# A gated quantised matmul and a feed-forward layer on one core: the front of the kernel loaded, shared out and ordered in another way

## The chip, the cores and the metric

The kernel runs on one core of a Trainium2 chip. The metric is the device time of one execution in microseconds (us). TensorE is called PE, its weight loads PEld, VectorE DVE, ScalarE ACT, GpSimd POOL, SyncE SP.

## What is computed

```python
# x: 2 x 512 x 1024, ctx: 2 x 1024 x 1024, W: 1024 x 1024, all float32
q1 = fake_quant(layernorm(x), x1_scale, x1_zp)      # round to 0..255, minus zero point, times scale
q2 = fake_quant(ctx, x2_scale, x2_zp)
x = x + tanh(g_xattn) * (q1 @ q2)                   # "y" in the kernel
x = x + tanh(g_ffn) * (layernorm(x) @ (W * s).T + bias)
```

## The kernel before

The 2 x 512 rows of x are eight tiles of 128 rows (t = 0 to 7; tiles 0 to 3 are batch 0). The contraction over 1024 is cut into eight blocks k of 128. Everything is written out by hand: each engine runs its own list in program order and waits on semaphores, and all loads go through SP's queue in the order in which they are issued. One load of x, ctx or W is 128 x 1024 float32, 512 KB.

For one tile of x: DVE makes mean and variance (`x_statistics`, L460 to L470), POOL the scale and shift (`x_root`, L281, L285), then `quantise_x` writes unsigned bytes, on ACT (L386) for tiles 1 and 3 and on DVE (L479) for tiles 0 and 2. PE transposes the bytes in pairs (`transpose_x`, L693, four instructions into `spare_bank`), and `keep_xT` takes the zero point off and writes the stationary operand `aT` (ACT, L395, or DVE, L484). A block of ctx is quantised (`quantise_ctx`, ACT L381 or DVE L488) and centred to bfloat16 (`centre_ctx`, POOL L301 or DVE L493). One *step* (t, k) of the first product is two matmuls of 512 columns (`attention_step`, L711).

In batch 0 the steps follow the arrival of the blocks of ctx (`first_attention(tiles, steps)`). Before block 7 is there, PE has work on 18 steps: tile 0 with k = 0 to 6, tile 1 with k = 0 to 5, tile 2 with k = 0 to 4. 16 steps follow it. Among the early steps stand 28, 40 and 20 filler matmuls (`fill`, L707) that multiply the identity by itself, after 72 such transposes at the very start (L781).

When the eight steps of a tile are done, DVE adds the product to x (`add_attention`, L499) and makes statistics of y (L509, L512, L503), POOL scale and shift (`y_root`, L290, L293), ACT normalises (`normalise`, L402; tile 0 in two halves), PE transposes (`transpose_y`, L702, eight instructions; tile 0's halves each wait for their half of `norm`), ACT writes the high fp16 part (`keep_high`, L409 for the halves of tile 0, L412), DVE the low part (`keep_low`, L520, L524), and PE multiplies both with the weights in fp16 (`first_ffn` and `ffn`, L728, 32 matmuls a tile, 16 with each part; `last_ffn`, L773). The weights are cast by ACT (L391) or POOL (L306), as `ACT_W` and `POOL_W` say. `first_ffn` works in halves of k: high part k = 0 to 3, low part k = 0 to 3, the transposes of tile 1, then k = 4 to 7. DVE adds the result (`add_ffn`, L532; the last tile in three parts, L540).

PE's list between the last block of ctx and `first_ffn` ends so:

```python
first_attention((0,), (7,))
transpose_x(3)
first_attention((1,), range(6, KT))
first_attention((2,), range(5, KT))
xT_kept(3)
pe.wait_ge(y_ready, 1)
first_attention((3,), range(6))
pe.wait_ge(y_ready, 2)
transpose_y(0)
first_attention((3,), range(6, KT))
```

Of the kernel before, what the change touches and what calls it, by code (L numbers as in the profile page):

```python
# [5 lines left out]
def gated_quant_matmul_ffn_kernel(nc, x, ctx_kv, w_t, bias, params, out):  # L6
# [19 lines left out]
    EPS = 1e-5  # L26
    PAIR = 2
    PAIRS = KT // PAIR
    ACT_W = (0, 2, 5, 6)
    POOL_W = (1, 3, 4, 7)  # L30
    ACT_CTX0, DVE_CTX0 = (1, 2, 3, 4, 5, 6, 7), (0,)
    POOL_CENTRED0, DVE_CENTRED0 = (0, 1, 3, 4), (2, 5, 6, 7)
    ACT_X, DVE_X = (1, 3, 4, 5, 6, 7), (0, 2)
    ACT_XT, DVE_XT = (0, 1, 3, 4, 5), (2, 6, 7)
    LATE_BIAS = TPB
    SLOTS = 4
    WARM = 72
# [27 lines left out]
    with stack:  # L65
# [6 lines left out]
        def sem(name):  # L72
            return stack.enter_context(nc.semaphore(name))
# [90 lines left out]

        x_stats_ready, x_mv_ready, x_var_ready = sem("x_stats_ready"), sem("x_mv_ready"), sem("x_var_ready")
        x_alpha_ready, x_nmean_ready, x_delta_ready = sem("x_alpha_ready"), sem("x_nmean_ready"), sem("x_delta_ready")
        x_u8_dve, x_u8_act, xT_ready = sem("x_u8_dve"), sem("x_u8_act"), sem("xT_ready")
        aT_act, aT_dve = sem("aT_act"), sem("aT_dve")

        ctx_u8_dve = sem("ctx_u8_dve")  # L170
# [30 lines left out]
        def _(sp):  # L201
            def load_x(t):
                sp.dma_start(y[:, t, :], x_rows[t]).then_inc(x_in[t], 16)  # L203

            def load_ctx(b, k):
                if b == 1:
                    if k in ACT_CTX0:
                        sp.wait_ge(ctx_u8_ready, u8_count(0, k))
                    else:
                        sp.wait_ge(ctx_u8_dve, DVE_CTX0.index(k) + 1)  # L210
                sp.dma_start(ctx_raw[:, k, :], ctx_rows[b, k // PAIR, k % PAIR]).then_inc(ctx_in[k], 16)  # L211

            load_x(0)
            load_ctx(0, 0)
            load_x(1)
            load_ctx(0, 1)
            load_x(2)
            load_ctx(0, 2)
            load_ctx(0, 3)
            load_x(3)  # L220
            for k in range(KH, KT):
                load_ctx(0, k)
            for k in range(KT):
                sp.dma_start(w_raw[:, k, :], w_rows[k]).then_inc(w_in[k], 16)
# [34 lines left out]
        def _(pool):  # L259
# [19 lines left out]
            def x_root(t):  # L279
                pool.wait_ge(x_var_ready, t + 1)  # L280
                nc.gpsimd.tensor_tensor(x_alpha[:, t:t + 1], x_var[:, t:t + 1], neg_half[:, :],  # L281
                                        ALU.pow).then_inc(x_alpha_ready, 1)
                pool.wait_ge(x_alpha_ready, t + 1)
                pool.wait_ge(x_nmean_ready, t + 1)
                nc.gpsimd.tensor_scalar(x_delta[:, t:t + 1], x_nmean[:, t:t + 1], x_alpha[:, t:t + 1], zero1, ALU.mult,  # L285
                                        ALU.add).then_inc(x_delta_ready, 1)
# [9 lines left out]
            def centre_ctx(b, k):  # L296
                if b == 1 or k in ACT_CTX0:
                    pool.wait_ge(ctx_u8_ready, u8_count(b, k))
                else:
                    pool.wait_ge(ctx_u8_dve, DVE_CTX0.index(k) + 1)  # L300
                nc.gpsimd.tensor_scalar(ctx_q[:, k, :], ctx_u8[:, k, :], nzero2[:, :], 1.0, ALU.add,  # L301
                                        ALU.mult).then_inc(ctx_q_pool, 1)
# [19 lines left out]

            x_root(0)
            pool.wait_ge(quant_ready, 3)
            centre_ctx(0, 0)
            x_root(1)
            centre_ctx(0, 1)
            x_root(2)
            centre_ctx(0, 3)
            centre_ctx(0, 4)  # L330
            x_root(3)
            cast_w(1)
            y_root(0)
            cast_w(3)
            y_root(1)
            cast_w(4)
            cast_w(7)
            y_root(2)
            y_root(3)
# [29 lines left out]
        def _(act):  # L369
# [14 lines left out]
            def quantise_x(t):  # L384
                act.wait_ge(x_delta_ready, t + 1)
                nc.scalar.activation(x_u8[:, t, :], y[:, t, :], ACT.Identity, bias=x_delta[:, t:t + 1],  # L386
                                     scale=x_alpha[:, t:t + 1]).then_inc(x_u8_act, 1)

            def cast_w(k):
                act.wait_ge(w_in[k], 16)  # L390
                nc.scalar.copy(w16[:, k, :], w_raw[:, k, :]).then_inc(w16_act, 1)  # L391
# [20 lines left out]
                    nc.scalar.copy(n_hi[:, t % SLOTS, :, :].rearrange("p k m -> p (k m)"), yT_banks(t)[:, :]).then_inc(hi_ready, 1)  # L412

            act.wait_ge(quant_ready, 3)
            keep_xT(0)
            quantise_ctx(0, 1)
            quantise_x(1)
            quantise_ctx(0, 2)
            keep_xT(1)
            for k in range(3, KT):  # L420
                quantise_ctx(0, k)
            quantise_x(3)
            keep_xT(3)
            cast_w(0)
            cast_w(2)
            normalise(0)
            keep_high(0)
            cast_w(5)
            normalise(1)
            cast_w(6)  # L430
            keep_high(1)
# [25 lines left out]
        def _(dve):  # L457
# [16 lines left out]
                    x_half_statistics(t, h)  # L474
                x_moments(t)

            def quantise_x(t):
                dve.wait_ge(x_delta_ready, t + 1)
                nc.vector.tensor_scalar(x_u8[:, t, :], y[:, t, :], x_alpha[:, t:t + 1], x_delta[:, t:t + 1], ALU.mult,  # L479
                                        ALU.add).then_inc(x_u8_dve, 1)  # L480

            def keep_xT(t):
                dve.wait_ge(xT_ready, bank_T_count(t))
                nc.vector.tensor_scalar(aT_pairs(t), bytes_T(t), zero1, None, ALU.subtract).then_inc(aT_dve, 1)  # L484
# [4 lines left out]
                                        ALU.add).then_inc(ctx_u8_dve, 1)  # L489

            def centre_ctx(k):
                dve.wait_ge(ctx_u8_ready, u8_count(0, k))
                nc.vector.tensor_scalar(ctx_q[:, k, :], ctx_u8[:, k, :], zero2, None, ALU.subtract).then_inc(ctx_q_dve, 1)  # L493

            def add_attention(t):
# [53 lines left out]
            def check_w(k):  # L549
# [4 lines left out]
                if k > 1:  # L554
# [2 lines left out]
                                               op0=ALU.mult, op1=ALU.not_equal,  # L557
                                               accum_out=inexact[:, k:k + 1]).then_inc(w_checked, 1)

            dve.wait_ge(params_in, 16)  # L560
            nc.vector.tensor_tensor(scale1_sq[:, :], scale1, scale1, ALU.mult).then_inc(par_chain, 1)
            nc.vector.reciprocal(inv2[:, :], scale2).then_inc(quant_ready, 1)
            nc.vector.tensor_scalar(nzero2[:, :], zero2, -1.0, None, ALU.mult).then_inc(quant_ready, 1)
            nc.vector.tensor_scalar(nzero1[:, :], zero1, -1.0, None, ALU.mult).then_inc(quant_ready, 1)
            x_half_statistics(0, 0)
            x_half_statistics(0, 1)
            x_moments(0)
            quantise_x(0)
            quantise_ctx(0)
            x_statistics(1)  # L570
            x_statistics(2)
            quantise_x(2)
            centre_ctx(2)
            keep_xT(2)
            x_statistics(3)
            centre_ctx(5)
            centre_ctx(6)
            centre_ctx(7)
            add_attention(0)
# [4 lines left out]
            keep_low(0)  # L584
            y_statistics(2)
            add_attention(3)
            y_statistics(3)
            keep_low(1)
            add_ffn(0)
            x_statistics(4)  # L590
            x_statistics(5)
# [91 lines left out]
        @block.tensor  # L683
        def _(pe):
            def transpose_x(t):
                if t in DVE_X:
                    pe.wait_ge(x_u8_dve, DVE_X.index(t) + 1)
                else:
                    pe.wait_ge(x_u8_act, ACT_X.index(t) + 1)
                pairs = x_u8[:, t, :].bitcast(bf16)  # L690
                for j in range(PAIRS):
                    cols = slice(j * P, (j + 1) * P)
                    last = nc.tensor.transpose(pairs_T(t)[:, cols], pairs[:, cols], ident_bf[:, :])  # L693
                last.then_inc(xT_ready, 1)

            def transpose_y(t):
                bank = yT_banks(t)
                for h in range(NH):
                    pe.wait_ge(norm_ready, h + 1 if t == 0 else norm_count(t))
                    for k in range(h * KH, (h + 1) * KH):  # L700
                        cols = slice(k * P, (k + 1) * P)
                        last = nc.tensor.transpose(bank[:, cols], norm[:, t % 2, cols], ident[:, :])  # L702
                    last.then_inc(yT_ready, 1)

            def fill(n):
                for _ in range(n):
                    nc.tensor.matmul(ffn_bank[:, 0:P], ident_bf[:, :], ident_bf[:, :], start=True, stop=True)  # L707

            def attention_step(bank, t, k):
                for h in range(NH):  # L710
# [81 lines left out]
                    pe.wait_ge(aT_dve, DVE_XT.index(t) + 1)  # L792

            transpose_x(0)
            fill(28)
            xT_kept(0)
            ctx_ready(0)
            first_attention((0,), (0,))
            fill(40)
            ctx_ready(1)  # L800
            first_attention((0,), (1,))
            transpose_x(1)
            fill(20)
            transpose_x(2)
            xT_kept(1)
            first_attention((1,), range(2))
            ctx_ready(2)
            first_attention((0, 1), (2,))
            xT_kept(2)
            first_attention((2,), range(3))  # L810
            ctx_ready(3)
            first_attention((0, 1, 2), (3,))
            ctx_ready(4)
            first_attention((0, 1, 2), (4,))
            ctx_ready(5)
            first_attention((0, 1), (5,))
            ctx_ready(6)
            first_attention((0,), (6,))
            ctx_ready(7)
            first_attention((0,), (7,))  # L820
            transpose_x(3)
# [1 line left out]
            first_attention((2,), range(5, KT))  # L823
            xT_kept(3)
            pe.wait_ge(y_ready, 1)
            first_attention((3,), range(6))
            pe.wait_ge(y_ready, 2)
            transpose_y(0)
            first_attention((3,), range(6, KT))

            def transpose_behind(t):
                pe.wait_ge(lo_ready, t + 1)
# [87 lines left out]
```

## Time and profile before

| | us |
|---|---|
| median of 3 runs (lowest, highest) | 112.3 (111.96, 112.43) |
| the profiled execution's own time | 112.2 |
| its span | 110.4 |
| PE busy | 103.4 (94%) |
| DVE, POOL, ACT busy | 79.6, 56.0, 52.7 |

The span runs from the first to the last recorded instruction; 1.8 us of the execution's own time lie outside it. Busy time of PE counts a matmul up to its modelled end, so neighbours overlap in it; the distance between starts is the pace.

### The profile page before, as it was taken

What the parts mean: (1) busy time and instruction counts of PE and PEld (TensorE: products, weight loads), DVE (VectorE), ACT (ScalarE), POOL (GpSimd) and SP (SyncE); (2) the same over time, 40 slices, a digit from 0 to 9 for tenths busy, and PEclk for the clock granted to TensorE, in tenths of its full rate; (3) what the DMA queues carried; (4) which work ended last, traced back from release to release, by engine and by line L of the source; (5) the groups of instructions that cost most, each with busy time, mean ns of one, the idle gap of its engine ahead of it and who ended that gap; (6) DMA issues with size and microseconds to landing.
All of it is one profiled execution on the core that took longest, in us unless ns stands there. A gap on an engine that the chain in (4) does not pass through costs nothing.

```text
span 110.4 us, 1745 instructions
## 1 busy us (share of the span) xinstructions
PE 103.4 (94%) x653; PEld 58.4 (53%) x658; DVE 79.6 (72%) x132; ACT 52.7 (48%) x50; POOL 56.0 (51%) x69
## 2 busy tenths in 40 slices
PE   2988999979899999999999999999999999999990
PEld 2977874434446446446446444464464554544670
DVE  0359688368898988992526628889879999999221
ACT  4006798877794682999997000435352030030000
POOL 3234919231593207988999980222089999000000
PEclk9999999999999999999999999999999999999999
DMA  1999999999999999500043144000000310040431
GB/s 47 325 372 423 417 410 405 413 410 408 408 414 408 405 408 408 200 3 3 0 190 135 61 190 190 0 0 3 0 0 6 150 40 0 0 190 0 190 142 56
DMA packets 6345, 21.62 MB, mean 196 GB/s; under 512 B 832, under 2 KB 1088, under 8 KB 6336
## 3 DMA queue, kind: packets, MB, share of 16 engines
q1 hardware_dynamic: 6192, 21.50, 49.5%
q8 instruction: 5, 0.08, 0.3%
q14 instruction: 4, 0.03, 0.1%
q10 hardware_dynamic: 144, 0.00, 0.1%
HBM read 17.31 MB, written 4.19 MB: 195 GB/s over the span
## 4 chain that ended last, share of the span: by engine, by line
PE 72%; DMA 13%; SPq 5%; DVE 3%; ACT 2%; issue 2%; POOL 1%; DVEq 0%
PE spare_bank L728 25%; PE ffn_bank L728 19%; DMA ctx_raw<-ctx_kv 13%; PE yT_bank L702 5%; PE ffn_bank L773 5%; PE att_bank L711 4%; SPq L211 3%; PE spare_bank L711 3%; PE ffn_bank L711 3%; PE yT_bank L711 3%; SPq L203 2%; PE yT_bank L773 2%; PE att_bank L702 2%; DVE y L499 1%; ACT ctx_u L381 1%
## 5 line engine op out<-in xcount | busy, mean ns | idle before, releaser
L314 POOL TENSOR_TENSOR y<-y,bias_g 128x1024 f32<-128x1024 f32 x8 | 21.6, 2721 | 0.2 <-DVE y L532 0.2
L381 ACT ACTIVATE ctx_u<-ctx_raw,par,inv 128x1024 uint8<-128x1024 f32 x15 | 18.1, 1230 | 1.0 <-DMA ctx_raw<-ctx_kv 0.9
L402 ACT ACTIVATE norm<-y,y_beta,y_alpha 128x1024 f32<-128x1024 f32 (+1 forms) x9 | 10.2, 1144 | 15.0 <-POOL y_beta L293 12.8
L301 POOL TENSOR_SCALAR ctx_q<-ctx_u,nzero 128x1024 bf16<-128x1024 uint8 x12 | 13.4, 1122 | 5.0 <-ACT ctx_u L381 3.2
L728 PE MATMUL spare_bank<-w,n_lo 128*128 128x512 f16 x64 | 14.6, 379 | 0.0
L728 PE MATMUL spare_bank<-w,n_hi 128*128 128x512 f16 x64 | 14.6, 379 | 0.0
L556 DVE SCALAR_TENSOR_TENSOR w_differs<-w,w_raw 128x1024 uint8<-128x1024 f16 x8 | 14.2, 1789 | 0.0
L290 POOL TENSOR_TENSOR y_alpha<-y_var,neg_half 128x1 f32<-128x1 f32 x8 | 4.4, 550 | 18.7 <-DVE y_var L503 18.7
L711 PE MATMUL att_bank<-ctx_q,aT 128*128 128x512 bf16 x45 | 11.7, 379 | 0.9 <-DVE ctx_q L493 0.6
L509 DVE BATCH_NORM_STATS2 y_stats<-y 128x6 f32<-128x512 f32 x16 | 10.3, 685 | 1.0
L728 PE MATMUL ffn_bank<-w,n_lo 128*128 128x512 f16 x48 | 10.8, 379 | 0.0
L728 PE MATMUL ffn_bank<-w,n_hi 128*128 128x512 f16 x48 | 10.8, 379 | 0.0
L460 DVE BATCH_NORM_STATS2 x_stats<-y 128x6 f32<-128x512 f32 x16 | 10.2, 680 | 0.0
L728 PEld LDWEIGHTS spare_bank<-w,n_hi 128*128 128x128 f16 x64 | 6.3, 98 | 7.3
L728 PEld LDWEIGHTS spare_bank<-w,n_lo 128*128 128x128 f16 x64 | 6.3, 98 | 6.9
L412 ACT CAST n_hi<-yT_bank 128x1024 f16<-128x1024 f32 x5 | 5.0, 1008 | 9.6 <-PE yT_bank L702 9.6
L711 PE MATMUL yT_bank<-ctx_q,aT 128*128 128x512 bf16 x31 | 7.8, 379 | 0.1
L524 DVE TENSOR_TENSOR n_lo<-yT_bank,n_hi 128x1024 f16<-128x1024 f32 x5 | 6.1, 1219 | 2.5 <-ACT n_hi L412 2.5
L386 ACT ACTIVATE x_u<-y,x_delta,x_alpha 128x1024 uint8<-128x1024 f32 x6 | 7.4, 1232 | 0.7 <-POOL x_delta L285 0.7
L711 PEld LDWEIGHTS att_bank<-ctx_q,aT 128*128 128x128 bf16 x48 | 4.5, 97 | 6.1 <-DVE ctx_q L493 1.3
L728 PEld LDWEIGHTS ffn_bank<-w,n_hi 128*128 128x128 f16 x48 | 4.7, 98 | 5.7
L781 PE MATMUL spare_bank<-ident_bf 128*128 128x128 bf16 x72 | 5.8, 259 | 2.0 <-POOL ident_bf L267 2.0
(79 smaller groups left out, 153.0 us busy)
## 6 DMA issues: line engine op xcount, KB each, us to landing
ctx_raw<-ctx_kv SPq DMA_DIRECT2D x16, 512.0 KB, 14.7
y<-x SPq DMA_DIRECT2D x8, 512.0 KB, 13.0
w_raw<-w_t SPq DMA_DIRECT2D x8, 512.0 KB, 16.6
out<-y SPq DMA_DIRECT2D x7, 512.0 KB, 2.6
bias_g<-bias SPq DMA_DIRECT2D x1, 512.0 KB, 15.9
out<-y SPq DMA_DIRECT2D x1, 256.0 KB, 2.0
out<-y SPq DMA_DIRECT2D x2, 128.0 KB, 1.9
par<-params ACTq DMA_DIRECT2D x1, 3.5 KB, 3.9
```

Source lines behind the costliest of these rows:

```text
L301: nc.gpsimd.tensor_scalar(ctx_q[:, k, :], ctx_u8[:, k, :], nzero2[:, :], 1.0, ALU.add, ALU.mult).then_inc(ctx_q_pool, 1)
L314: nc.gpsimd.tensor_tensor(y[:, t, :], y[:, t, :], bias_g[:, :], ALU.add).then_inc(y_bias_ready, 1)
L381: nc.scalar.activation(ctx_u8[:, k, :], ctx_raw[:, k, :], ACT.Identity, bias=zero2, scale=inv2[:, :]).then_inc(ctx_u8_ready, 1)
L386: nc.scalar.activation(x_u8[:, t, :], y[:, t, :], ACT.Identity, bias=x_delta[:, t:t + 1], scale=x_alpha[:, t:t + 1]).then_inc(x_u8_act, 1)
L402: nc.scalar.activation(norm[:, t % 2, cols], y[:, t, cols], ACT.Identity, bias=y_beta[:, t:t + 1], scale=y_alpha[:, t:t + 1]).then_inc(nor ...
L460: nc.vector.bn_stats(x_stats[:, t, h, :], y[:, t, half(h)]).then_inc(x_stats_ready, 1)
L509: nc.vector.bn_stats(y_stats[:, t, h, :], y[:, t, half(h)]).then_inc(y_stats_ready, 1)
L556: nc.vector.scalar_tensor_tensor(out=w_differs[:, k % 2, :], in0=w16[:, k, :], scalar=1.0, in1=w_raw[:, k, :], op0=ALU.mult, op1=ALU.not_e ...
L702: last = nc.tensor.transpose(bank[:, cols], norm[:, t % 2, cols], ident[:, :])
L711: last = nc.tensor.matmul(bank[:, half(h)], aT[:, t % SLOTS, k, :], ctx_q[:, k, half(h)], start=(k == 0), stop=(k == KT - 1))
L728: return nc.tensor.matmul(bank[:, half(h)], rows[:, t % SLOTS, k, :], w16[:, k, half(h)], start=(rows is n_hi and k == 0), stop=(rows is n ...
L773: last = nc.tensor.matmul(bank, rows[:, (NT - 1) % SLOTS, k, :], w16[:, k, cols], start=(rows is n_hi and k == 0), stop=(rows is n_lo and ...
```

## The change

Loads: x0, x1, ctx0, x2, ctx1 to ctx5, x3, ctx6, ctx7 in place of x0, ctx0, x1, ctx1, x2, ctx2, ctx3, x3, ctx4 to ctx7. ACT quantises all tiles of x; DVE keeps the transposes of tiles 0 and 1, ACT those of 2 and 3; DVE quantises and centres block 3. ACT casts weight blocks 1 and 6, POOL the other six. The filler matmuls are gone, `transpose_y(0)` is cut in two with one step of tile 3 between its halves, and DVE does `keep_low(1)` before `y_statistics(3)`.

```diff
-    ACT_W = (0, 2, 5, 6)
-    POOL_W = (1, 3, 4, 7)
-    ACT_CTX0, DVE_CTX0 = (1, 2, 3, 4, 5, 6, 7), (0,)
-    POOL_CENTRED0, DVE_CENTRED0 = (0, 1, 3, 4), (2, 5, 6, 7)
-    ACT_X, DVE_X = (1, 3, 4, 5, 6, 7), (0, 2)
-    ACT_XT, DVE_XT = (0, 1, 3, 4, 5), (2, 6, 7)
+    ACT_W = (1, 6)
+    POOL_W = (0, 2, 3, 4, 5, 7)
+    ACT_CTX0, DVE_CTX0 = (0, 1, 2, 4, 5, 6, 7), (3,)
+    POOL_CENTRED0, DVE_CENTRED0 = (0, 1, 4, 5), (2, 3, 6, 7)
+    ACT_XT, DVE_XT = (2, 3, 4, 5), (0, 1, 6, 7)
@@ SP: loads
             load_x(0)
+            load_x(1)
             load_ctx(0, 0)
-            load_x(1)
-            load_ctx(0, 1)
             load_x(2)
-            load_ctx(0, 2)
-            load_ctx(0, 3)
+            for k in range(1, 6):
+                load_ctx(0, k)
             load_x(3)
-            for k in range(KH, KT):
+            for k in range(6, KT):
                 load_ctx(0, k)
@@ POOL
             x_root(0)
             pool.wait_ge(quant_ready, 3)
+            x_root(1)
             centre_ctx(0, 0)
-            x_root(1)
+            x_root(2)
             centre_ctx(0, 1)
-            x_root(2)
-            centre_ctx(0, 3)
             centre_ctx(0, 4)
+            centre_ctx(0, 5)
             x_root(3)
-            cast_w(1)
+            cast_w(0)
+            cast_w(2)
             y_root(0)
             cast_w(3)
+            cast_w(4)
             y_root(1)
-            cast_w(4)
+            cast_w(5)
             cast_w(7)
@@ ACT
             act.wait_ge(quant_ready, 3)
-            keep_xT(0)
+            quantise_x(0)
+            quantise_ctx(0, 0)
+            quantise_x(1)
             quantise_ctx(0, 1)
-            quantise_x(1)
             quantise_ctx(0, 2)
-            keep_xT(1)
-            for k in range(3, KT):
+            quantise_x(2)
+            quantise_ctx(0, 4)
+            keep_xT(2)
+            for k in range(5, KT):
                 quantise_ctx(0, k)
             quantise_x(3)
             keep_xT(3)
-            cast_w(0)
-            cast_w(2)
+            cast_w(1)
             normalise(0)
             keep_high(0)
-            cast_w(5)
             normalise(1)
@@ DVE
+            x_half_statistics(0, 0)
+            x_half_statistics(0, 1)
             dve.wait_ge(params_in, 16)
             ...
-            x_half_statistics(0, 0)
-            x_half_statistics(0, 1)
             x_moments(0)
-            quantise_x(0)
-            quantise_ctx(0)
             x_statistics(1)
             x_statistics(2)
-            quantise_x(2)
+            keep_xT(0)
+            keep_xT(1)
             centre_ctx(2)
-            keep_xT(2)
+            quantise_ctx(3)
+            centre_ctx(3)
             x_statistics(3)
-            centre_ctx(5)
             centre_ctx(6)
             centre_ctx(7)
@@ DVE, later
             add_attention(3)
+            keep_low(1)
             y_statistics(3)
-            keep_low(1)
@@ PE
             transpose_x(0)
-            fill(28)
+            transpose_x(1)
             xT_kept(0)
             ctx_ready(0)
             first_attention((0,), (0,))
-            fill(40)
             ctx_ready(1)
             first_attention((0,), (1,))
-            transpose_x(1)
-            fill(20)
-            transpose_x(2)
             xT_kept(1)
             first_attention((1,), range(2))
+            transpose_x(2)
             ctx_ready(2)
             first_attention((0, 1), (2,))
+            ctx_ready(3)
+            first_attention((0, 1), (3,))
             xT_kept(2)
-            first_attention((2,), range(3))
-            ctx_ready(3)
-            first_attention((0, 1, 2), (3,))
+            first_attention((2,), range(4))
             ctx_ready(4)
-            first_attention((0, 1, 2), (4,))
+            first_attention((0, 1), (4,))
             ctx_ready(5)
-            first_attention((0, 1), (5,))
+            first_attention((0,), (5,))
+            first_attention((2,), (4,))
             ctx_ready(6)
             first_attention((0,), (6,))
+            first_attention((1,), (5,))
             ctx_ready(7)
             first_attention((0,), (7,))
             ...
             pe.wait_ge(y_ready, 1)
-            first_attention((3,), range(6))
+            first_attention((3,), range(7))
             pe.wait_ge(y_ready, 2)
-            transpose_y(0)
-            first_attention((3,), range(6, KT))
+            transpose_y_half(0, 0)
+            first_attention((3,), (7,))
+            transpose_y_half(0, 1)
```

## Rows read from the trace of the kernel before

**Rows 1.** The chain that ended last: start, duration (us), what.
```profile
6.62 14.45 DMA ctx_raw<-ctx_kv
...
21.10 1.25 ACT ctx_u L381
...
23.83 1.29 DVE y L499
...
31.21 3.45 PE spare_bank L728 x16
...
105.70 1.87 PE yT_bank L773 x16
...
107.59 0.48 DVE y L540
```

**Rows 2.** Timeline of PE, 22 to 31.1 us: start, us, instruction, idle before.
```profile
22.02 0.59 PE L711 MATMUL att_bank<-ctx_q,aT 128*128 128x512 bf16 x2
23.18 0.61 PE L711 MATMUL att_bank<-ctx_q,aT 128*128 128x512 bf16 x2 [0.56 <-DVE ctx_q L493]
...
26.01 2.75 PE L711 MATMUL att_bank<-ctx_q,aT 128*128 128x512 bf16 x12
29.08 1.27 PE L702 MATMUL yT_bank<-ident,norm 128*128 128x128 f32 x8 [0.32 <-ACT norm L402]
30.18 1.03 PE L711 MATMUL att_bank<-ctx_q,aT 128*128 128x512 bf16 x3
31.05 1.89 PE L728 MATMUL spare_bank<-w,n_hi 128*128 128x512 f16 x8
```

**Rows 3.** Timeline of ACT.
```profile
15.39 3.49 ACT L381 ACTIVATE ctx_u<-ctx_raw,par,inv 128x1024 uint8<-128x1024 f32 x3
19.83 2.51 ACT L381 ACTIVATE ctx_u<-ctx_raw,par,inv 128x1024 uint8<-128x1024 f32 x2 [0.95 <-DMA ctx_raw<-ctx_kv]
...
28.12 1.52 ACT L402 ACTIVATE norm<-y,y_beta,y_alpha 128x512 f32<-128x512 f32 x2 [1.08 <-POOL y_beta L293]
29.74 1.23 ACT L409 CAST n_hi<-yT_bank 128x512 f16<-128x512 f32 x2
...
38.58 1.24 ACT L402 ACTIVATE norm<-y,y_beta,y_alpha 128x1024 f32<-128x1024 f32 x1 [0.86 <-POOL y_beta L293]
```

**Rows 4.** Timeline of DVE.
```profile
4.87 1.28 DVE L460 BATCH_NORM_STATS2 x_stats<-y 128x6 f32<-128x512 f32 x2
...
7.76 0.81 DVE L479 TENSOR_SCALAR x_u<-y,x_alpha,x_delta 128x1024 uint8<-128x1024 f32 x1 [1.07 <-POOL x_delta L285]
...
15.59 1.28 DVE L484 TENSOR_SCALAR aT<-spare_bank,par 128x1024 bf16<-128x1024 uint8 x1
...
31.36 1.28 DVE L520 TENSOR_TENSOR n_lo<-yT_bank,n_hi 128x512 f16<-128x512 f32 x2
```

**Rows 5.** Timeline of POOL.
```profile
18.93 0.78 POOL L281 TENSOR_TENSOR x_alpha<-x_var,neg_half 128x1 f32<-128x1 f32 x1
...
23.72 1.05 POOL L306 TENSOR_SCALAR w<-w_raw 128x1024 f16<-128x1024 f32 x1 [3.57 <-DMA w_raw<-w_t]
...
34.46 0.55 POOL L290 TENSOR_TENSOR y_alpha<-y_var,neg_half 128x1 f32<-128x1 f32 x1 [1.19 <-DVE y_var L503]
```

**Rows 6.** The warm-up transposes L781, windows 2 to 5 and 5.5 to 7.8: durations min/median/max in ns.
```profile
L781 PE MATMUL spare_bank<-ident_bf x29: 263/311/311, 2.0 to 5.0; 128*128 128x128 bf16 x29
...
L781 PE MATMUL spare_bank<-ident_bf x41: 219/219/281, 5.3 to 7.6; 128*128 128x128 bf16 x41
```

**Rows 7.** L781 again, two stretches of 2 us: PE busy (count), PEld busy (count), granted clock, DMA share, GB/s.
```profile
3.00:5.00 2.00, 2.00 (x22) 2.00 (x20) 1.00 1.06 356
5.50:7.50 2.00, 2.00 (x39) 2.00 (x37) 1.00 0.97 350
```

More of the change, by code:

```diff
@@ L166, in gated_quant_matmul_ffn_kernel @@
         x_alpha_ready, x_nmean_ready, x_delta_ready = sem("x_alpha_ready"), sem("x_nmean_ready"), sem("x_delta_ready")
-        x_u8_dve, x_u8_act, xT_ready = sem("x_u8_dve"), sem("x_u8_act"), sem("xT_ready")
+        x_u8_ready, xT_ready = sem("x_u8_ready"), sem("xT_ready")
         aT_act, aT_dve = sem("aT_act"), sem("aT_dve")
@@ L386, in quantise_x @@
                 nc.scalar.activation(x_u8[:, t, :], y[:, t, :], ACT.Identity, bias=x_delta[:, t:t + 1],
-                                     scale=x_alpha[:, t:t + 1]).then_inc(x_u8_act, 1)
+                                     scale=x_alpha[:, t:t + 1]).then_inc(x_u8_ready, 1)
             def cast_w(k):
@@ L475, in x_statistics @@
                 x_moments(t)
[L477 to L480, printed above, removed]
             def keep_xT(t):
@@ L491, in centre_ctx @@
             def centre_ctx(k):
-                dve.wait_ge(ctx_u8_ready, u8_count(0, k))
+                if k in DVE_CTX0:
+                    dve.wait_ge(ctx_u8_dve, DVE_CTX0.index(k) + 1)
+                else:
+                    dve.wait_ge(ctx_u8_ready, u8_count(0, k))
                 nc.vector.tensor_scalar(ctx_q[:, k, :], ctx_u8[:, k, :], zero2, None, ALU.subtract).then_inc(ctx_q_dve, 1)
@@ L685, in transpose_x @@
             def transpose_x(t):
[L686 to L689, printed above, removed]
+                pe.wait_ge(x_u8_ready, t + 1)
                 pairs = x_u8[:, t, :].bitcast(bf16)
@@ L694, in transpose_x, with transpose_y_half @@
                 last.then_inc(xT_ready, 1)
+            def transpose_y_half(t, h):
+                bank = yT_banks(t)
+                pe.wait_ge(norm_ready, h + 1 if t == 0 else norm_count(t))
+                for k in range(h * KH, (h + 1) * KH):
+                    cols = slice(k * P, (k + 1) * P)
+                    last = nc.tensor.transpose(bank[:, cols], norm[:, t % 2, cols], ident[:, :])
+                last.then_inc(yT_ready, 1)
             def transpose_y(t):
-                bank = yT_banks(t)
                 for h in range(NH):
[L699 to L707, printed above, removed]
+                    transpose_y_half(t, h)
             def attention_step(bank, t, k):
```

## The prediction

> **What bounds the kernel now.** I read the chain of waits first. From its end backwards it is PE work alone down to 31.21 us: the last addition of DVE at 107.59, the last products, and before them matmuls in an unbroken row [rows 1]. Whatever changes after 31 us is worth something only if it leaves a hole in PE's row; whatever brings the start of `first_ffn` forward brings the end forward by the same amount, if nothing else is late.
>
> Before 31 us the chain is another one: the loads, 14.45 us up to the landing of ctx block 7 at 21.07, then ACT quantises it, DVE centres it, PE does step (0, 7) at 23.18, DVE adds at 23.83, and statistics, scale and shift of tile 0 lead to its normalisation at 28.12 [rows 1 to 3]. In that path no instruction is edited. Twelve loads of 512 KB stand before its landing in the old order and twelve in the new one, so I let block 7 land at the same time.
>
> Then PE's timeline between those two regimes. It shows where PE stands still after block 7: at 29.08 it waits for the first half of `norm`. The twelve matmuls that begin at 26.01 have a pace of 0.215 (16 take 3.45 [rows 1]), so PE could have begun the next thing at 28.59: 0.49 us are lost. Four transposes take 0.43 (half of the 0.87 that eight take when dense: 0.109 each), but the eight of tile 0 are followed by the next matmul only at 30.18 and not at 29.95: another 0.23, spent on the second half of `norm` [rows 2]. Together 0.72 us of idle PE ahead of the dense part, while two steps of tile 3 (0.86 us) still wait behind the transposes. Before block 7 PE is idle as well, 22.6 to 23.18, and there nothing is to be had, as it waits for the load.
>
> **The change part by part.**
>
> *Order of the last steps.* Removed from behind the transposes and put into the holes: step (3, 6) ahead of them, step (3, 7) between the halves. Seven steps end at 28.59 + 0.43 = 29.02. The first half of `norm` is seen at 29.08 as before, so transposes 29.08 to 29.51, step (3, 7) to 29.94, second half to 30.37 (its `norm` half ends at 28.12 + 1.52 = 29.64 [rows 3], in time). PE is free for `first_ffn` at 30.37 and not at 31.05. Now the next wait: the high part of half 0. ACT begins it at 29.74, behind its own normalisation, and the two copies take 1.23, the first about 0.6; with 0.1 for the hand-over it is seen at 30.45 [rows 3]. So `first_ffn` begins at 30.45: a gain of 31.05 - 30.45 = **0.60 us**, bounds 0.4 (a hand-over twice as long) and 0.72 (no hole left). The low part of half 0 is next: DVE starts it at 31.36 and two take 1.28, so one is there at about 32.05; PE asks for it at 30.45 + 8 x 0.215 = 32.17 [rows 4]. Margin 0.12: barely in time, and a reason for the lower bound. The low part starts behind `add_attention(2)`, which does not move.
>
> *The loads and ACT's list.* ACT now has, before block 6: x0, ctx0, x1, ctx1, ctx2, x2, ctx4, the transposed tile 2, ctx5. Their pace is 1.13 (three in 3.49, less the overlap [rows 3]). Start: today x0 is quantised at 7.76, when its shift is there [rows 4]. Statistics of x0 now stand ahead of four small operations on the parameters, which costs 0.3 us if x0 lands just at 4.87 and gives up to 0.6 if it lands earlier; I take no change. Nine operations of 1.13 end at 17.9, at the latest at 18.8 if ctx2, sixth load as before, is awaited until 13.3. Block 6 lands at 19.83, where ACT already waits 0.95 today [rows 3]. So 1 to 2 us of cover; the three added quantisations (1.23 each) cost nothing, and without the cover would cost up to 1.13 each. Queued behind a late ACT would be blocks 6 and 7, which is the path.
>
> *DVE and POOL in the front.* DVE: statistics of tiles 1 and 2 until about 11.8, then two `keep_xT` of 1.28 (until 14.3 at the latest), block 2, block 3 once it has landed (about 15.4), statistics of tile 3, its load now tenth (landed by 17.65, where ACT takes the tenth load without a wait today [rows 3]) until 19.5, and block 6 at 21.1: cover of 1.6 us. POOL: ctx5 at 18.8 to 19.9, then the root of tile 3 (0.78 [rows 5]) ahead of ACT's need at 22.24. Cost 0, by that cover.
>
> *PE before block 7, clock high.* Step (0, 0) can begin only when DVE has kept tile 0, at about 12 to 13 and not at 10.73. The 18 steps before block 7 need 18 x 0.43 = 7.8 us; from 13 they fit before 23.18 with 2.4 us over, but they follow arrivals: block 4 centred at about 17, block 5 at about 19.9, block 6 at 21.9. After the last arrival two steps are left, 0.86 us, done at 22.8. Cost 0, cover 0.4 us.
>
> *The fillers.* They are 88 matmuls, all hidden. Taking them out frees time in which nothing waits; what they may do is hold the clock. The granted clock column reads 1.00 in every stretch, so the level has to be read from durations. The same transpose takes 311 ns at first and 219 ns later [rows 6], and in 2 us there are 22 and 39 of them [rows 7]: pace (2.00 + 0.31) / 22 = 0.105 and (2.00 + 0.22) / 39 = 0.057, which are 128 columns at 1.2 and at 2.4 GHz. So the low level exists here and PE left it after some 3.5 us of dense work. Without fillers PE does, between 7.8 and 13, eight transposes of tiles 0 and 1 and a step or two: about 1.3 us of work in 5.2. No row shows PE so idle, so whether the clock falls is open; from below, it costs nothing; from above, all 36 matmuls run at the low pace, 36 x 0.42 = 15.1 us from 12.5, so that step (0, 7) comes at some 28 and not at 23.18, plus 5. If it falls, dense low-level work starts at about 13.2, and by the row of the start it ends some 3.5 us later, near 17. I worked the order through at the low pace: by 18, the steps through tile 1's block 2 are done and about ten or eleven remain, 4.5 us, ready at 22.6 to 23.2: still no loss. I take 0.
>
> The Trainium skill, "TensorE: Matmul & The Clock Gate", Part 1, says that the throttled state is the default and activity releases it, which speaks against taking fillers out; Part 4 says that transposes do not count as busy in the same way, but here the durations fall from 311 to 219 ns while PE runs transposes alone [rows 6], so the measurement decides against that part.
>
> *Weights.* POOL has six casts of 1.05 and ACT two. Weight 1 landed at 23.7 [rows 5], one load more every 1.28. POOL: weight 0 at 22.4, weight 2 at 25.0, done 26.1, ahead of `y_root(0)` at 27.17; weights 3 and 4 done at 30.15, `y_root(1)` at 30.34; weights 5 and 7 done at 33.3, `y_root(2)` at 34.46 [rows 5]. PE needs weight 3 at 31.1 and weights 4 to 7 at 34.8. Cost 0; the thinnest cover is 0.2 at `y_root(1)`, and being late there delays a normalisation that has 1.5 us.
>
> *`keep_low(1)` before `y_statistics(3)`.* DVE waits for the high part of tile 1 (ready about 35.9), so statistics of tile 3 end some 1.3 us later and its normalisation moves from 38.58 [rows 3] to about 39.9. PE needs it when it transposes tile 3, close to 50: no cost. Queued behind it on ACT is the first block of batch 1, wanted near 62.
>
> **Sum.** -0.60 + 0 = -0.60 us: span 110.4 - 0.6 = 109.8, own time 112.2 - 0.6 = 111.6. The median of the runs is 0.1 above the profiled one: 112.3 - 0.6 = **111.7 us**. Faster or slower than "within 0.5%" means by 0.56 us, about what a measurement can tell from no change, and 0.60 stands just beyond it.
>
> **The rivals.**
> 1. *The clock falls and stays low too long (slower).* Place: steps before block 7. The low level costs half of each us that it lasts once PE is the one behind. It decides from about 18.5 us on: ending there it costs nothing, ending at 19.6 step (0, 7) is 0.7 late and the gain is gone (112.4), at 21 it is 1.5 late, 112.3 - 0.6 + 1.5 = 113.2; to the end of these steps 116. For it: the sparse stretch from 7.8. Against it: the work from 13 on is denser at the low pace. By the rule of the Trainium skill's page above, that the throttled state is the default, the clock would fall here.
> 2. *The hole moves on (no difference).* The tile 0 path sets the start, not PE: normalised at 28.12, transposed, copied, and the low part at 32.05. If the low part is 0.2 later or the copy 0.1 to 0.2 late, the gain is 0.3 to 0.5: 111.8 to 112.0. For it: margins of 0.08 and 0.12 only.
> 3. *ACT or DVE is late for block 6 or 7.* All x on ACT eats the wait of 0.95; a front that starts 1 us late and a late ctx2 make 0.5 us: 112.2.
>
> **How the numbers follow.** Forecast 0.44 (0.40 of it beyond 0.56 us, 0.04 just short of it); rival 1 0.21 (0.18 slower by over 0.5%, 0.03 not); rival 2 0.22; rival 3 0.13 (0.04 slower). The forecast's own range, 0.5 to 0.9 gained with the scatter of the runs (0.2), is 111.4 to 111.8. Adding the cases gives faster 0.40, same 0.38, slower 0.22. The range takes all of rival 2 and the first half of rival 1: 111.3 to 113.0; left out are 0.06 below and 0.13 above.
>
> **What would show it.** Right: step (0, 7) at 23.2 with idle PE ahead of it; no wait of PE between 26 and 30.4; the first L728 at about 30.45; from there the chain all PE. Matmuls of L711 with the 379 ns of today before 23 us show the high level; longer ones, at a pace near 0.42 (four times 0.105), the low one, and rival 1 if they reach past 18.5. ACT idle ahead of block 6 refutes rival 3. The prediction is wrong if step (0, 7) is later than 23.5, or if PE waits at the first L728 or at the low part by more than 0.2.

## The result, and the profile after

| | before | after |
|---|---|---|
| median of 6 runs (lowest, highest), us | 112.25 (111.66, 112.56) | 111.36 (110.09, 111.89) |
| ratio, 95% interval | | 0.9888 (0.9846 to 0.9930) |
| profiled execution, own time and span | 112.2, 110.4 | 111.28, 109.5 |
| step (0, 7) starts | 23.18 | 22.85 |
| first L728 (after: L722) starts | 31.05 | 30.08 |

Faster by 1.1% in the ratio, which is 1.26 us and about twice the 0.60 us that was forecast, and by 0.89 us in the medians, with a scatter between runs of 1.8 us against 0.9 before. (In this and in all comparisons below the ratio leaves out runs more than 1.5% above the fastest of the same kernel, here two of the six of the changed kernel; the medians do not.)

The chain of waits of the changed kernel: start, duration, what; it answers to [rows 1, 2]. In the new program L381 quantises ctx, L492 centres it on DVE, L705 is the first product, L696 transposes y, L722 is the product with the weights.

```profile
13.39 1.03 PE att_bank L705 x2
14.43 1.71 PE yT_bank L705 x4
16.13 0.44 PE spare_bank L688 x4
16.57 0.02 issue
16.60 1.11 ACT aT L395
17.71 3.40 ACT ctx_u L381 x3
21.11 0.02 issue
21.13 1.67 DVE ctx_q L492
22.80 0.05 issue
22.85 0.61 PE att_bank L705 x2
...
25.84 3.02 PE att_bank L705 x14
28.86 0.52 PE yT_bank L696 x4
29.38 0.43 PE att_bank L705 x2
29.81 0.44 PE yT_bank L696 x4
30.24 3.45 PE spare_bank L722 x16
```

Two things differ from the forecast. From step (0, 7) to the first product with the weights are 30.08 - 22.85 = 7.23 us; before 31.05 - 23.18 = 7.87: 0.64 less, the forecast part. But the load of block 7 is gone from the chain. PE and ACT stand there instead, step (0, 7) is 0.33 earlier, and its centring takes 1.67 us where each block took 0.75.

The loads. A DMA answer for a short stretch gives the time from issue to landing of what is issued in it. First the eleventh and the twelfth load before (ctx 6 issued at 6.0, ctx 7 at 6.6), then the same two after (issued at 5.6 and 6.2):

```profile
ctx_raw<-ctx_kv SPq DMA_DIRECT2D x1, 512.0 KB, 13.8
ctx_raw<-ctx_kv SPq DMA_DIRECT2D x1, 512.0 KB, 14.4
```
```profile
ctx_raw<-ctx_kv SPq DMA_DIRECT2D x1, 512.0 KB, 12.5
ctx_raw<-ctx_kv SPq DMA_DIRECT2D x1, 512.0 KB, 13.2
```

So block 7 landed at 21.07 before [rows 1: 6.62 + 14.45] and at 6.2 + 13.2 = 19.4 after. Listing every load so: from the fifth on they land 1.3 us apart, except for one gap of 2.7 us, which is before between the tenth (17.1) and the eleventh (19.8), after between x6 (33.5) and x7 (36.2). The only other traffic in each gap is one packet of the queue "q8 instruction". DMA by queue, packets, MB, share of 16 engines, in 17.1 to 17.2 before, then in 33.1 to 33.2 after:

```profile
q1 hardware_dynamic: 14, 0.05, 122.1%
q8 instruction: 1, 0.02, 68.5%
```
```profile
q1 hardware_dynamic: 8, 0.03, 81.1%
q8 instruction: 1, 0.02, 69.0%
```

About 16 KB (five packets make 0.08 MB in the page before), 68.5% of 16 engines for 0.1 us, which is 1.1 us of one engine. A load of 512 KB must be spread over most of the sixteen: the first one lands 3.65 us after its issue (`0.74 3.65 DMA y<-x`), while a single engine at the fetch's pace would need some 35 (an estimate: 32 times 1.1). So what holds up one engine can hold up every load behind it. This packet is a fetch of instructions. Three theories are set against each other in the experiments: F, the fetch is PE's and delays the loads behind it; L, the new order of the loads brings block 7 earlier; C, only the clock matters.

The clock. Windows of the changed kernel: duration, busy (count) of PE, PEld, DVE, ACT, POOL, granted clock, DMA share, GB/s:

```profile
12.00:13.00 1.00, 0.60 (x2) 0.11 (x2) 1.00 (x2) 1.00 (x2) 0.89 (x2) 1.00 1.00 410
13.00:14.00 1.00, 0.61 (x2) 0.28 (x3) 1.00 (x2) 1.00 (x2) 0.33 (x1) 0.66 0.99 406
14.00:15.00 1.00, 1.00 (x3) 0.29 (x2) 0.96 (x3) 1.00 (x2) 0.00 (x0) 0.50 1.08 434
15.00:16.00 1.00, 1.00 (x4) 0.36 (x3) 0.65 (x1) 0.57 (x1) 0.33 (x1) 0.50 1.00 401
16.00:17.00 1.00, 1.00 (x8) 0.62 (x7) 0.11 (x1) 0.40 (x1) 0.78 (x1) 0.64 1.01 406
17.00:18.00 1.00, 1.00 (x6) 0.47 (x5) 1.00 (x2) 1.00 (x2) 0.00 (x0) 1.00 1.05 418
```

It fell to the 1.2 GHz level for 3.4 us (what the shares lack of 1.00 adds up to 1.7, at half clock), after PE had run only eight transposes and two matmuls since 8.3. It is back at 16.7: the place and the length that the prediction had worked through.

### The profile page after: what moved, and what is told of

The parts are those of the page before. It is cut to its first block, busy times and chain, and to the rows that moved or that the text cites. A ratio compares the mean times of both kernels' runs of the same rounds, so it can differ in the third digit from the quotient of the medians.

```text
span 109.5 us, 1571 instructions
## 1 busy us (share of the span) xinstructions
PE 100.6 (92%) x567; PEld 54.5 (50%) x570; DVE 80.0 (73%) x131; ACT 52.1 (48%) x49; POOL 57.9 (53%) x71
## 4 chain that ended last, share of the span: by engine, by line
PE 79%; ACT 8%; DVE 4%; DMA 3%; POOL 2%; issue 1%; ACTq 0%
PE spare_bank L722 25%; PE ffn_bank L722 19%; PE att_bank L705 8%; PE yT_bank L705 5%; ACT ctx_u L381 5%; PE yT_bank L696 5%; PE ffn_bank L767 5%; PE ffn_bank L705 4%; DMA y<-x 3%; PE spare_bank L705 3%; ACT x_u L386 2%; PE yT_bank L767 2%; PE att_bank L696 2%; DVE ctx_q L492 2%; DVE x_stats L461 1%; POOL ctx_q L299 1%
## 5 line engine op out<-in xcount | busy, mean ns | idle before, releaser
L312 POOL TENSOR_TENSOR y<-y,bias_g 128x1024 f32<-128x1024 f32 x8 | 21.6, 2715 | 0.2 <-DVE y L531 0.2
L402 ACT ACTIVATE norm<-y,y_beta,y_alpha 128x1024 f32<-128x1024 f32 (+1 forms) x9 | 10.2, 1145 | 18.1 <-POOL y_beta L291 15.8
L381 ACT ACTIVATE ctx_u<-ctx_raw,par,inv 128x1024 uint8<-128x1024 f32 x15 | 18.0, 1230 | 0.0
L299 POOL TENSOR_SCALAR ctx_q<-ctx_u,nzero 128x1024 bf16<-128x1024 uint8 x12 | 13.3, 1114 | 5.6 <-ACT ctx_u L381 5.4
L722 PE MATMUL spare_bank<-w,n_lo 128*128 128x512 f16 x64 | 14.6, 379 | 0.0
L722 PE MATMUL spare_bank<-w,n_hi 128*128 128x512 f16 x64 | 14.6, 379 | 0.0
L705 PE MATMUL att_bank<-ctx_q,aT 128*128 128x512 bf16 x47 | 12.6, 394 | 1.4 <-DVE aT L480 0.9
L386 ACT ACTIVATE x_u<-y,x_delta,x_alpha 128x1024 uint8<-128x1024 f32 x8 | 9.9, 1233 | 2.8 <-POOL x_delta L283 2.8
L722 PE MATMUL ffn_bank<-w,n_hi 128*128 128x512 f16 x48 | 10.8, 379 | 0.0
L722 PE MATMUL ffn_bank<-w,n_lo 128*128 128x512 f16 x48 | 10.8, 379 | 0.0
L722 PEld LDWEIGHTS spare_bank<-w,n_hi 128*128 128x128 f16 x64 | 6.2, 98 | 7.1
L722 PEld LDWEIGHTS spare_bank<-w,n_lo 128*128 128x128 f16 x64 | 6.2, 98 | 6.9 <-DVE n_lo L519 0.3
L705 PE MATMUL yT_bank<-ctx_q,aT 128*128 128x512 bf16 x31 | 8.7, 412 | 0.1
L775 PE MATMUL spare_bank<-ident_bf 128*128 128x128 bf16 x72 | 6.3, 272 | 2.0 <-POOL ident_bf L265 2.0
L705 PEld LDWEIGHTS att_bank<-ctx_q,aT 128*128 128x128 bf16 x48 | 4.5, 101 | 7.1 <-DVE aT L480 1.1
L722 PEld LDWEIGHTS ffn_bank<-w,n_hi 128*128 128x128 f16 x48 | 4.7, 98 | 5.7
## 6 DMA issues: line engine op xcount, KB each, us to landing
bias_g<-bias SPq DMA_DIRECT2D x1, 512.0 KB, 17.4
```

Of the source, the lines that this page charges most:

```text
L312: nc.gpsimd.tensor_tensor(y[:, t, :], y[:, t, :], bias_g[:, :], ALU.add).then_inc(y_bias_ready, 1)
L381: nc.scalar.activation(ctx_u8[:, k, :], ctx_raw[:, k, :], ACT.Identity, bias=zero2, scale=inv2[:, :]).then_inc(ctx_u8_ready, 1)
L402: nc.scalar.activation(norm[:, t % 2, cols], y[:, t, cols], ACT.Identity, bias=y_beta[:, t:t + 1], scale=y_alpha[:, t:t + 1]).then_inc(nor ...
L705: last = nc.tensor.matmul(bank[:, half(h)], aT[:, t % SLOTS, k, :], ctx_q[:, k, half(h)], start=(k == 0), stop=(k == KT - 1))
L722: return nc.tensor.matmul(bank[:, half(h)], rows[:, t % SLOTS, k, :], w16[:, k, half(h)], start=(rows is n_hi and k == 0), stop=(rows is n ...
```

## The experiments

Labels with b_ are the kernel before with one or two edits, those with a_ the changed kernel with one or two; after_again has none, and best is described at the end. Block 7 of ctx is the twelfth load in every kernel. What the profiles show together (the tenth of a us in which the q8 fetch starts, landings of loads 11 and 12, start of step (0, 7)), with the median of the runs and the ratio to the kernel before on the same chip:

| kernel | q8 fetch | loads 11, 12 land | step (0, 7) | median | ratio (interval) |
|---|---|---|---|---|---|
| before | 17.1 | 19.8, 21.1 | 23.18 | 112.25 | 1 |
| after | 33.1 | 18.1, 19.4 | 22.85 | 111.36 | 0.989 (0.985, 0.993) |
| b_fill_loop | 33.6 | 18.4, 19.7 | 24.3 | 113.57 | 1.012 (1.010, 1.015) |
| b_no_fill | 34.6 | 18.4, 19.7 | 24.5 | 113.64 | 1.012 (1.008, 1.016) |
| a_warm_straight | 17.2 | 19.6, 20.9 | 22.98 | 111.53 | 0.994 (0.991, 0.996) |
| a_fill_loop | 27.2 | 18.2, 19.4 | 21.55 | 110.29 | 0.985 (0.981, 0.989) |
| b_tail | 17.4 | 20.3, 21.5 | 23.65 | 111.51 | 0.993 (0.991, 0.996) |
| b_fill_60 | 18.9 | 18.8, 21.5 | 23.57 | 112.10 | 0.998 (0.995, 1.001) |
| a_fill_loop_warm_straight | 17.7 | 18.8, 20.9 | 22.95 | 111.75 | 0.996 (0.993, 0.998) |
| a_pool_held | 32.5 | 18.8, 20.0 | 22.33 | 110.76 | 0.984 (0.980, 0.987) |
| after_again | 32.9 | 19.0, 20.3 | 22.85 | 111.62 | 0.988 (0.983, 0.992) |
| b_tail_no_fill | 35.0 | 18.4, 19.7 | 24.9 | 113.27 | 1.011 (1.008, 1.015) |
| best | 20.3 | 18.2, 19.5 | 21.58 | 110.34 | 0.985 (0.984, 0.987) |

In every one a wide gap in the landings, 2.0 to 2.7 us against 1.3, goes with the fetch: the landing at which it opens comes between 0.4 us before the start of the fetch and 1.0 us after it. (In five profiles, b_tail, b_fill_60, a_fill_loop_warm_straight, a_pool_held and after_again, the fourth load already lands 0.4 to 0.9 us later than in their relatives, and in all of them but b_fill_60 the wide gap is a narrower one, 2.0 to 2.4. The cause of that early delay stays open.)

**Instructions of PE and its work, taken apart in the kernel before.** The fillers in loops of four:

```diff
             def fill(n):
-                for _ in range(n):
-                    nc.tensor.matmul(ffn_bank[:, 0:P], ...)
+                with pe.Fori(0, n // 4) as _:
+                    for _ in range(4):
+                        nc.tensor.matmul(ffn_bank[:, 0:P], ...)
```

> The kernel before, its 88 filler matmuls issued from loops of four: the same work for PE, about 130 fewer matmul and weight-load instructions in its program. Theory F (a 16 KB fetch of PE's instructions sits in the stream of loads at 17.1 us and holds back every load behind it by 1.4 us; fewer instructions move it behind block 7): the fetch is later than 20 us, ctx block 7 lands near 19.5 and not at 21.0, step (0, 7) starts near 22.6 (PE's own work is then the limit), time about 0.5 us less than before (ratio 0.995). Theory L (the order of the loads itself makes block 7 land earlier in the changed kernel): landing stays at 21.0, no change. Theory C (only the clock matters): no change.

The fetch moved from 17.1 to 33.6 and block 7 landed at 19.7, with the old order of the loads: theory F holds for the landing, theory L falls (the new order is worth 0.2 to 0.3: 19.7 against 19.4 with a late fetch, 21.1 against 20.9 with an early one). The time missed all forecasts, since looped matmuls are slower. The second group of fillers, here and then in the kernel b_tail, whose front is that of the kernel before, with the fillers written out:

```profile
11.86 3.58 PE L708 MATMUL ffn_bank<-ident_bf 128*128 128x128 bf16 x40
15.29 0.60 PE L712 MATMUL att_bank<-ctx_q,aT 128*128 128x512 bf16 x2
```
```profile
10.96 2.40 PE L710 MATMUL ffn_bank<-ident_bf 128*128 128x128 bf16 x40
13.41 0.38 PE L714 MATMUL att_bank<-ctx_q,aT 128*128 128x512 bf16 x1
```

3.58 us and not 2.40; step (0, 1) is 1.9 later and PE itself becomes the limit of step (0, 7), at 24.3.

**No fillers in the kernel before:** `- fill(28)`, `- fill(40)`, `- fill(20)`.

> The kernel before without its 88 filler matmuls. Theory F: the fetch moves far behind block 7, which lands near 19.5; PE is free sooner, step (0, 7) near 22.0; if the clock holds, 1.0 us less than before (0.991), with a clock that falls for 2 to 3 us about 0.3 to 0.8 less. Theory L: block 7 at 21.0, no gain, and a loss where the clock falls (0 to +1 us). Theory C: loss only.

Block 7 at 19.7, as F says, and yet 1.4 us slower, more than any theory gave (the fetch was forecast right, the cost of the clock too low). Its windows (duration, PE busy, clock, DMA share, GB/s):

```profile
12.00:13.00 1.00, 0.00 (x0) 0.70 1.05 426
13.00:19.00 6.00, 5.15 (x18) 0.50 1.03 409
19.00:20.00 1.00, 1.00 (x6) 0.89 1.02 406
```

The low level lasts 6.8 us and not 3.4: in the old order PE waits 1.9 us ahead of step (0, 1) at 13.25, again ahead of 15.1 and of 15.9, and comes to dense work only then. The fillers were worth 1.4 us there, even with the early fetch that they bring.

**The landing, in the changed kernel.** The warm-up written out, `- with pe.Fori(0, WARM // KT) ... for _ in range(KT)`, `+ for _ in range(WARM)`:

> The changed kernel with its 72 warm-up transposes written out and not looped: the same work, 128 more instructions of PE. Theory F: PE's fetch comes before 20 us and not at 33.1, so block 7 lands about 1.4 us later (near 20.8) and the time is 0.5 to 1.2 us more than that of the changed kernel, near 112.2. Theory L: no change, near 111.3.

The fetch came to 17.2 and block 7 to 20.9, as forecast, but the median hardly moved, 111.53 against 111.36, and step (0, 7) is at 22.98 instead of 22.85. In the changed kernel, where the clock is low, PE's own steps end at 22.6 and DVE's late centring makes it 22.85 (see below); here they end at 22.65 and the load is the last wait, by 0.3. The runs say the same: six of the seven lie between 111.31 and 111.55 at mean clocks of 0.98 to 1.00, so the clock costs nothing that can be seen here, and at a clock of 1.00 the 128 instructions cost 1.4 us (111.53 against the 110.1 of the changed kernel's runs at 1.00). One run took 138.87 us at a granted clock of 0.757; its cause stays open, and it is not in the ratio. The same pair was then run with the clock held.

**The clock, in the changed kernel.** Fillers back, looped:

```diff
             transpose_x(0)
+            fill(28)
             transpose_x(1)
+            fill(12)
             xT_kept(0)
             ctx_ready(0)
             first_attention((0,), (0,))
+            fill(8)
```

> The changed kernel with 48 filler matmuls in loops of four (28 behind the transposes of tile 0, 12 behind those of tile 1, 8 behind step (0, 0)), 24 more instructions. If the low clock between 13.3 and 16.6 us costs time in the changed kernel, the clock now holds at 1.00, every run is near the fastest of the changed kernel (110.1), ratio to before 0.981, and the scatter of 1.8 us between runs shrinks. If the low clock is hidden by the waits for loads, the time stays near 111.3 and the scatter has another cause.

> The changed kernel with 48 looped fillers (clock held) and, in addition, the warm-up written out, which brings PE's fetch ahead of block 7. Theory F: block 7 lands 1.3 to 1.5 us later than with the looped warm-up (20.9, not 19.4), and as the clock is high nothing else is the limit, so step (0, 7) starts near 22.9 and the time is 1.2 to 1.4 us more than with the looped warm-up: 111.6. If the landing is not on the path: 110.3.

110.29 and 111.75: clock at 1.00 in both, 1.46 us apart in the medians (ratios 0.9854 and 0.9957: 1.2), and the step (0, 7) waits for block 7 in both. PE's timeline of the second, with the wait for DVE's centring:

```profile
21.31 0.59 PE L710 MATMUL yT_bank<-ctx_q,aT 128*128 128x512 bf16 x2
22.95 0.61 PE L710 MATMUL att_bank<-ctx_q,aT 128*128 128x512 bf16 x2 [1.05 <-DVE ctx_q L492]
```

With the clock high the fetch costs 1.2 to 1.5 us in the runs, so theory C falls. The profiled pair shows 1.40 at step (0, 7) (22.95 and 21.55) and 1.4 at the landing, but 0.6 of that stood already in the landings ahead of the fetch, the early delay named above; the clean pair for the landing is the changed kernel and a_warm_straight, 19.4 and 20.9. And the changed kernel with the clock held is 1.1 us faster in the medians than without; ratios 0.9854 and 0.9888, intervals that overlap, so this alone does not settle it. Nor was every run near 110.1, as had been expected: four were at 109.93 to 110.33 and two at 111.14 and 111.15, at clocks of 0.995 to 1.00, for a reason that no profile shows.

**The fetch at the edge.** `- fill(28)` alone in the kernel before:

> The kernel before without its first 28 filler matmuls; the other 60 stay, written out. 56 fewer instructions. Theory F: the fetch of PE's instructions moves from 17.1 us to beyond 20, block 7 lands near 19.6; PE, not delayed by loops, starts step (0, 7) at 22.0 to 22.6, 0.5 to 1.1 us less than before (ratio 0.991 to 0.995) if the clock holds. If the gap from 7.8 to 10.7 makes the clock fall as it does without any fillers, 0.5 to 1.5 us more than before.

The fetch moved less far than expected, to 18.9, between the landings of blocks 6 and 7, and the time split in two: six runs of 111.46 to 111.66, five of 112.54 to 112.84 (and one of 113.34 at a clock of 0.981). A fetch just ahead of or just behind the last packets of block 7 would do that, and the place of one packet would be worth 1.0 us; the profile is of the upper group and shows it ahead. That it lies behind in the lower group is not shown.

**The order of the last steps alone,** in the kernel before:

> The kernel before with only the last steps' order changed (step (3, 6) ahead of the transposes of tile 0, step (3, 7) between their halves). Prediction's sum: the first product with the weights starts 0.60 to 0.65 us sooner after step (0, 7), 111.6 (ratio 0.9945). Theory that the next wait takes it back (high or low part of half 0): less than 0.3 us, ratio above 0.997.

112.34 to 111.51, ratio 0.9931 (0.9906 to 0.9955): 0.5% to 0.9%, or 0.5 to 1.1 us, with the forecast's 0.60 inside. From step (0, 7) to the first L731 are 30.88 - 23.65 = 7.23, as in the changed kernel. (The profiled run is its slowest, 112.33, with the early delay of the loads named above; it lies ahead of this stretch.)

**DVE against POOL.** In the changed kernel, DVE and then POOL, where the second line is the centring of block 7 and the last one the first weight cast:

```profile
20.00 0.75 DVE L492 TENSOR_SCALAR ctx_q<-ctx_u,par 128x1024 bf16<-128x1024 uint8 x1 [1.28 <-ACT ctx_u L381]
21.13 1.66 DVE L492 TENSOR_SCALAR ctx_q<-ctx_u,par 128x1024 bf16<-128x1024 uint8 x1 [0.38 <-ACT ctx_u L381]
```
```profile
20.90 0.34 POOL L283 TENSOR_SCALAR x_delta<-x_nmean,x_alpha,par 128x1 f32<-128x1 f32 x1
21.20 1.05 POOL L304 TENSOR_SCALAR w<-w_raw 128x1024 f16<-128x1024 f32 x1
```

The edit: `+ pool.wait_ge(ctx_q_dve, len(DVE_CENTRED0))` ahead of `cast_w(0)`.

> The changed kernel, with GpSimd's first weight cast held until DVE has centred ctx block 7. In the profile of the changed kernel DVE's centring of block 7 took 1.66 us and not 0.75 while that cast (1.05 us) ran beside it. If the two get in each other's way: 0.75 us again, step (0, 7) at 22.6 (PE's earlier steps are then the limit), 0.25 us less where the clock is low and up to 0.9 less where it is high; the median near 111.0. If the 1.66 has another cause: unchanged, 111.3.

0.75 again, and PE's own steps are the last wait, with step (0, 7) at 22.33. But the low stretch of this profile begins 1.0 us earlier than in the changed kernel's (12.3, not 13.3), so that PE itself is done sooner, and the 0.5 cannot be put down to the cast. Nor do the times show a gain: the median of 110.76 is 0.6 below that of the changed kernel, the ratios, 0.9837 and 0.9888 on different chips, overlap, and its two runs at a clock of 1.00 took 110.32 and 110.55, against 110.1. In a_fill_loop the same two meet the other way round:

```profile
20.74 0.76 DVE L492 TENSOR_SCALAR ctx_q<-ctx_u,par 128x1024 bf16<-128x1024 uint8 x1 [0.53 <-ACT ctx_u L381]
```
```profile
20.79 1.61 POOL L304 TENSOR_SCALAR w<-w_raw 128x1024 f16<-128x1024 f32 x1 [0.37 <-DMA w_raw<-w_t]
```

By their starts DVE is ahead in both, by 0.07 and 0.05. The difference is what POOL did just before: in the changed kernel it is still in the small x_delta operation (20.90 to 21.24) when DVE begins, and DVE is the one that gets longer; in a_fill_loop POOL is idle for 0.37, DVE is first, and the cast gets longer. So whoever comes second waits for the first. That is what the Trainium skill has in "SBUF — State Buffer", section "SBUF: two separate sides": VectorE and GpSimd share a pair of ports, which is an exclusive lock and not a split of bandwidth. The traces agree: the second one is longer by 0.9 and 0.56, the first by nothing.

**The changed kernel again, and the two edits of PE together.**

> The changed kernel again, unchanged, beside the other two on one chip. If its scatter comes from the clock (a low stretch that differs from run to run, in the profiled run 13.3 to 16.6 us), runs with a mean granted clock of 1.00 lie near 110.1 to 110.6 and those of 0.97 near 111.9; a fit over the runs gives 0.3 to 0.6 us for each 0.01. If the clock is hidden, time and clock are unrelated.

All twelve runs of the changed kernel by mean granted clock: 1.00: 110.09, 110.08; 0.984: 110.60, 111.11; 0.980 to 0.982: 111.28, 111.44, 111.45; 0.969: 111.79, 111.83, 111.84, 111.89, 112.71. Most of the scatter goes with the clock: from 110.1 to a middle of 111.8 for 0.031, or 0.55 us for each 0.01, inside the 0.3 to 0.6 expected. Of some 110 us, 0.984 and 0.969 are 3.5 and 6.8 us at half clock (an estimate), close to the two lengths in the windows above. Not all of it is the clock: 112.71 stands 0.9 above the others at 0.969. In the profile of the repetition PE's own steps are the last wait for step (0, 7), again at 22.85, and the weight cast is the one that waits for DVE (`21.59 0.75` on DVE, `21.64 1.61` on POOL): who waits for whom differs between executions of the same kernel.

> The kernel before with both the new order of the last steps and no fillers, but with its old loads, its old sharing out and its old order in front. If the gains add up, the time is that of the kernel without fillers (113.6) less 0.7, or 112.9, and what separates it from the changed kernel (111.4) is the worth of the new front where the clock falls: 1.5 us. If the new front is worth nothing, it is near 111.4.

113.27, only 0.4 below b_no_fill (on another chip) where 0.7 was forecast. In the profiles the order of the last steps has its 0.64 (from step (0, 7) to the first product with the weights 7.23 and not 7.87), but the low stretch ends at 20.4 and not at 19.2, and step (0, 7) is 0.4 later: the clock's scatter is as large as the gain. The new front is worth the rest where no fillers stand, 1.65 us in the medians on this chip. The changed kernel has PE in dense work from 13.4 on and a low stretch of 3.4 us; this one is still low at 20.

**The clock and the landing both kept.** The changed kernel, the same 48 fillers written out, and the cast held:

> The changed kernel with 48 filler matmuls written out (28, 12, 8; not looped) and GpSimd's first weight cast held until DVE has centred block 7. Clock at 1.00, PE's fetch near 23 us (48 matmuls at 0.215 ahead of 33.1) and so still behind block 7, which lands at 19.4; step (0, 7) at 21.5; 110.1 to 110.3 in nearly every run, ratio 0.981. If the fetch comes ahead of block 7, 111.5.

110.34, ratio 0.9851 (0.9836 to 0.9867) to the kernel before, five runs within 0.12 us. Against the changed kernel it wins by steadiness: its median is 1.3 us below that on the same chip (111.62) and ten of the twelve runs of the changed kernel are slower than all five, but the two at a clock of 1.00 are 0.2 faster, and the ratios, 0.9851 and 0.9875, overlap. How much of it the held cast gives is not shown. The fetch came to 20.3 and not 23, yet behind block 7 and with a second weight block as the one delayed, which nothing waits for.

## Why the prediction was wrong

- **The order of the last steps: right.** -0.60 forecast, -0.64 in the profile, and b_tail alone shows it. No wait of PE at the first product with the weights, and none at the low part.
- **"I let block 7 land at the same time" [rows 1]: the step that failed.** It landed 1.65 us earlier, at 19.4. Eleven loads stand ahead of it in both orders, but they were not the only traffic. Of the 14.45 us in the chain, 1.4 were the fetch of PE's instructions, brought forward by the 88 fillers; the remaining 0.2 to 0.3 of the 1.65 are the new order of the loads. "Taking them out frees time in which nothing waits" missed that they are also instructions. With the clock high, step (0, 7) goes from 23.18 to 21.6 (a_fill_loop, best): 1.6 us, which with 0.64 gives 110.0; the two runs at 1.00 have 110.1. The sign that the prediction named for being right, idle PE ahead of a step (0, 7) at 23.2, did not show: the step came at 22.85, and the load was not what it waited for.
- **The fillers' clock at 0: wrong price, right mechanism.** The clock fell where and for as long as worked out, and PE was ready at 22.6, the lower of "22.6 to 23.2". Against a load landing at 21.0 that is free; against one landing at 19.4 it takes back 1.0 of the 1.6 (22.6 against 21.6). Rival 1's rule that the low level costs only once PE is behind fits this; its point was then not 18.5 but about 14.7 (an estimate: the 16.7 at which the low stretch ended, less twice the 1.0), as the last wait had moved. By its own rule of half of each us its two examples, 0.7 for 19.6 and 1.5 for 21, should have been 0.55 and 1.25. Without fillers the old order was 1.4 us slower in spite of its early landing (b_no_fill); in the new one the low clock costs about 1. The Trainium skill's rule that the throttled state is the default and activity releases it ("TensorE: Matmul & The Clock Gate", Part 1) spoke against taking the fillers out, and the trace agrees with it: the granted clock was 0.50 from 13.3 to 16.7.
- **ACT's and DVE's cover: half right.** ACT's nine operations were done at 18.8, the late bound, as `keep_xT(2)` waited 1.03 us for PE at the low clock; block 6, landed at 18.1, and block 7 then stood in a queue, and block 7 was taken up at 19.87, 0.5 after its landing. That is rival 3's sign, no idle ACT ahead of block 6, hidden here behind PE's own 22.6. The order of POOL's weight casts was costed at 0 by its own due times only, though by the prediction's own numbers the first cast, at 22.4, stood beside the centring of block 7, at 22.37 in the kernel before; in the profiled execution that centring lost 0.9, of which 0.25 on the path, and in after_again nothing.
- The sum of the profiled run is then: order -0.64; the load landing early -1.6; clock +1.0; DVE beside POOL +0.25; together -0.99, and the first product with the weights starts at 30.08 and not 31.05, 0.97 earlier, the own time being 0.92 less. The medians differ by 0.89, the ratio says 1.26 (0.8 to 1.7); they differ because the ratio has neither of the two runs at the lowest clock, 0.969. That the median of 111.36 still comes near the forecast of 111.7 is luck: a gain of 1.6 and costs of 1.25, all three costed at nothing, largely cancel.

## What to carry to other kernels

Where a burst of loads sets the pace, look for packets of the instruction queues among them: straight-line code is traffic (shown here for PE's), and one gap of double width in the landings is its mark. Fillers are bought with instructions; keep as many as hold the clock, place their fetch behind the last load that anything waits for, and loop only what may be slow. When the last wait moves, cost again whatever was free by the old one.

## What the runs showed of the hardware

- One instruction fetch of about 16 KB occupies one of the sixteen DMA engines for 1.1 us and delays the loads queued behind it by 0.7 to 1.4 us (thirteen profiles). Why it can be 0.3 more than the engine was held stays open.
- Matmuls of 128 columns in a loop of four take 90 ns each (40 in 3.58, b_fill_loop), written out 60 (40 in 2.40, b_tail), both at a granted clock of 1.00.
- Two instructions of DVE and POOL that meet cost the second one 0.56 to 0.9 us and the first nothing (the changed kernel, a_fill_loop, after_again).
- The granted clock column showed the fall at 13.3 us as 0.50, but not the low level of the first transposes, which read 1.00 with the longer durations of [rows 6]: durations decide.
